# Filter bands in HBM: 16-row tap-major rows, and one transfer per group of four convolution steps

**Profiler page.** How to read it: one execution, slowest core, us unless ns; L and a number is a source line. 1 busy time by engine, 2 the same in 40 slices (tenths; PEclk the granted TensorE clock), 3 DMA queues, 4 the chain that set the end, 5 groups by cost and what they waited for, 6 DMA issues and landing times. The chain is left out here.

```text
span 948.0 us, 21180 instructions; the slowest of 8 cores (927.1 to 948.0 us)
## 1 busy us (share of the span) xinstructions
PE 582.6 (61%) x9250; PEld 367.3 (39%) x9250; DVE 389.7 (41%) x756; ACT 329.7 (35%) x425; POOL 256.7 (27%) x430
## 2 busy tenths in 40 slices
PE   0178597358975994772283483563656775656645
PEld 0044372234642542350162361542334543434535
DVE  3749857125844270351521713232322321432216
ACT  0101122485237044652273472242423531433110
POOL 4000001540213024753342543214141322531000
PEclk9998578578786886666597695876777878789879
DMA  8936307741392658526557557978888999899749
GB/s 268 281 85 223 133 1 239 174 132 37 89 281 75 115 159 198 149 85 142 94 161 176 146 166 209 300 263 268 249 279 238 303 309 292 275 291 310 276 95 289
DMA packets 142989, 186.22 MB, mean 196 GB/s; under 512 B 106608, under 2 KB 124784, under 8 KB 133552
## 3 DMA queue, kind: packets, MB, share of 16 engines
q1 hardware_dynamic: 133536, 85.16, 35.2%
q10 hardware_dynamic: 9360, 99.70, 31.8%
HBM read 152.32 MB, written 32.51 MB: 195 GB/s over the span
## 5 line engine op out<-in xcount | busy, mean ns | idle before, releaser
L327 PE MATMUL conv_ps<-xs,ws 128*32 128x256 f32 x2048 | 172.5, 490 | 73.7 <-issue 18.7
L284 ACT COPY xs<-xs 32x2512 f32<-32x2512 f32 x64 | 146.5, 2289 | 122.0 <-POOL xs L260 114.1
L303 DVE COPY xs<-xs 64x2504 f32<-64x2504 f32 x50 | 82.0, 1641 | 247.4 <-ACT xs L284 247.3
L327 PEld LDWEIGHTS conv_ps<-xs,ws 128*32 128x32 f32 x2048 | 74.4, 135 | 156.0 <-issue 94.6
L275 POOL TENSOR_TENSOR ws<-bands,ch_mask 128x256 f32<-128x256 f32 x128 | 90.3, 722 | 95.4 <-DMA bands<-band 95.4
L1453 PE MATMUL m_ps<-xt,xr 128*32 128x64 f32 x4224 | 83.1, 241 | 43.2 <-issue 40.9
L1453 PEld LDWEIGHTS m_ps<-xt,xr 128*32 128x32 f32 x4224 | 76.7, 125 | 55.0 <-issue 52.8
L252 POOL COPY xs<-rim 32x144 f32<-32x144 f32 x64 | 22.8, 356 | 261.8 <-DMA xs<-in_x_steps 261.8
L699 DVE BATCH_NORM_STATS2 stats<-xt 128x6 f32<-128x256 f32 x256 | 84.9, 410 | 20.7 <-DMA xt<-in_x_pix 20.7
L787 DVE STREAM_TRANSPOSE xt<-xt 128x1024 f32<-128x1024 f32 x64 | 73.0, 1206 | 0.0
L295 ACT ACTIVATE stage<-conv_ps,cbias 128x256 f32<-128x256 f32 x128 | 53.9, 474 | 38.4 <-PE conv_ps L327 37.5
(11 more groups left out here) (132 smaller groups left out, 668.9 us busy)
## 6 DMA issues: line engine op xcount, KB each, us to landing
xt<-in_wts ACTq DMA_DIRECT2D x31, 2048.0 KB, 11.4
xt<-in_x_pix ACTq DMA_DIRECT2D x11, 2048.0 KB, 13.3
xs<-in_x_steps SPq DMA_DIRECT2D x64, 315.0 KB, 5.5
y_rest<-stage SPq DMA_DIRECT2D x48, 256.0 KB, 5.5
xt<-in_x_pix SPq DMA_DIRECT2D x5, 2048.0 KB, 20.0
bands<-band SPq DMA_DIRECT2D x128, 64.0 KB, 4.3
spec<-xh SPq DMA_DIRECT2D x2, 2112.0 KB, 8.8
y_blk<-stage SPq DMA_DIRECT2D x16, 256.0 KB, 3.5
```

What stands on the lines that cost most here:

```text
L284: self.nc.scalar.copy(self.xs[QP:2 * QP, n % XR, :, 0:ERUN - 1], self.xs[0:QP, n % XR, :, 1:ERUN]).then_inc(self.copied, 1)
L303: self.nc.vector.tensor_copy(self.xs[2 * QP:4 * QP, n % XR, :, 0:ERUN - 2], self.xs[0:2 * QP, n % XR, :, 2:ERUN]).then_inc(self.shifted, 1)
L327: ins = self.nc.tensor.matmul(self.ps[n % 2][QP * q:QP * (q + 1), part], lhs, rhs, start=s == 0, stop=s == 1)
```

**Old kernel.**

| | us |
|---|---|
| three runs | 944.54, 945.27, 955.77 (median 945.27) |
| the profiled execution | 949.84 |
| its span, slowest core (core 3) | 948.0 |
| the other cores' spans | 927.1 to 940.3 |
| busy: PE / DVE / ACT / POOL | 582.6 / 389.7 / 329.7 / 256.7 |

**Computes.**

```python
# layer 0
x0    = group_norm(x)
key   = softmax(K_w @ x0 + K_b, over the 4096 pixels)       # 49 maps per image
fil   = x0 @ key^T                                          # (512 channels, 7, 7) per image
fil   = relu(layer_norm(conv0_w @ fil + conv0_b) * ln_w + ln_b)
fil   = conv1_w @ fil + conv1_b
x     = x + depthwise_conv7x7(x0, fil)                      # one filter per image and channel
# layer 1
x_ft  = fft2(group_norm(x))                                 # over the two 64-wide axes
out   = the weights1/weights2 products of the first and last 64 channels, zero elsewhere
x     = x + real(ifft2(out))
```

**Change tried.**

`band` is laid out the other way round: 16 rows (`j`, `c`), and in each row the pairs one after the other with 16 tap rows (BAND = 16, 128 B) each. The zeros behind a pair's taps are no longer stored: a window that is shifted by `e` tap rows reads on into the next pair, whose first nine tap rows are zero. So the windows of 32 neighbouring pairs are one run of 4,096 B, and a group is one transfer of 128 runs. Behind the last pair of images 0 and 1 a pad of 64 B of zeros is stored once, at the start. The store of an image is now two transfers, one per `t`, in runs of 128 B: 128 partitions x 16 rows = 2,048 runs each for images 0 and 1; for images 2 and 3, of which only block steps are convolved, 17 partitions x 16 rows = 272 runs each.

```diff
@@ -53,9 +53,9 @@
 HALVES = 2
 PAIRQ = QUADS * HALVES
 SLOTS = PCH * PAIRQ
-BAND = 3 * EROWS - 1
-PROW = JT * PCH * BAND * JW
-WIN = 2 * EROWS * JW
+BAND = 2 * EROWS
+WIN = BAND * JW
+BROWS = JT * PCH
 BLOCK_STEPS, REST_STEPS = FCH // SLOTS, REST // SLOTS
 GSTEPS = BLOCK_STEPS
 GPAIRS = GSTEPS * PAIRQ
@@ -185,6 +185,7 @@
         self.rims_set = sem("rims_set")
         self.cbias_set = sem("cbias_set")
         self.band_stored = sem("band_stored")
+        self.pad_stored = sem("pad_stored")
         self.bands_in = [sem(f"bands_in{i}") for i in range(BR)]
         self.edged = sem("edged")
         self.rimmed = sem("rimmed")
@@ -223,13 +224,13 @@
     def load_bands(self, sp, g):
 
         img, pair, _ = STEPS[ORDER[GSTEPS * g]]
-        sp.wait_ge(self.band_stored, 16 * (img + 1))
+        sp.wait_ge(self.pad_stored, 16)
+        sp.wait_ge(self.band_stored, 16 * TPAIRS * (img + 1))
         if g >= BR:
             sp.wait_ge(self.expanded, 2 * GSTEPS * (g - BR + 1))
-        for e in range(EROWS):
-            row = self.band[img, pair, JW * e:JW * e + WIN]
-            src = bass.AP(row.tensor, row.offset, [[BAND * JW, JT * PCH], [PROW, GPAIRS], [1, WIN]])
-            sp.dma_start(self.bands[e::EROWS, g % BR], src).then_inc(self.bands_in[g % BR], 16)
+        first = self.band[img, pair * WIN:(pair + 1) * WIN]
+        src = bass.AP(first.tensor, first.offset, [[PAIRN * WIN, BROWS], [JW, EROWS], [1, GPAIRS * WIN]])
+        sp.dma_start(self.bands[:, g % BR].rearrange("p q w -> p (q w)"), src).then_inc(self.bands_in[g % BR], 16)
 
     def wait_stores(self, eng, steps):
         for r in range(ST):
@@ -266,7 +267,7 @@
         g = n // GSTEPS
         if n >= WR:
             pool.wait_ge(self.step_done, n - WR + 1)
-        pool.wait_ge(self.bands_in[g % BR], 16 * EROWS * (g // BR + 1))
+        pool.wait_ge(self.bands_in[g % BR], 16 * (g // BR + 1))
         q0 = PAIRQ * (n % GSTEPS)
         shape = [P, PAIRQ * 2, PCH, EROWS]
         wins = self.bands[:, g % BR, q0:q0 + PAIRQ].rearrange("p q (s e o) -> p o (q s) e", s=2, o=JW)
@@ -503,8 +504,11 @@
 
             def band_out(b):
                 sp.wait_ge(p_band, TPAIRS * JW * (b + 1))
-                sp.dma_start(conv.band[b].rearrange("(p t) r -> p (t r)", t=TPAIRS), bandw[:].rearrange("p t j c u q -> p (t j c u q)")
-                             ).then_inc(conv.band_stored, 16)
+                rows = P if b < OWN else BLOCK_PAIRS // TPAIRS + 1
+                dst = conv.band[b, 0:BROWS * PAIRN * WIN].rearrange("(r p t w) -> t p r w", r=BROWS, t=TPAIRS, w=WIN)
+                for t in range(TPAIRS):
+                    sp.dma_start(dst[t, 0:rows], bandw[0:rows, t].rearrange("p j c u q -> p (j c) (u q)")
+                                 ).then_inc(conv.band_stored, 16)
 
             def bands_in(b):
 
@@ -540,6 +544,9 @@
                 load_x(sp, 0, slot)
             sp.wait_ge(x_in[NCH - 1], 16)
             load_x(sp, 1, kept_slot(1))
+            sp.wait_ge(bandw_clear, 1)
+            sp.dma_start(conv.band[0:OWN, BROWS * PAIRN * WIN:], bandw[0:OWN, 0, 0, 0, 0:EROWS, :].rearrange("p u q -> p (u q)")
+                         ).then_inc(conv.pad_stored, 16)
             sp.wait_ge(conv.xs_clear, 1)
             conv.upto("load", XR - 1, lambda m: conv.load(sp, m))
             schedule(step, pieces, SP_AT)
@@ -561,9 +568,9 @@
                 centre = filw[:, :, TAPS // 2:TAPS // 2 + 1]
                 nc.gpsimd.tensor_scalar(centre, centre, 1.0, None, ALU.add).then_inc(p_centre, 1)
                 if b:
-                    pool.wait_ge(conv.band_stored, 16 * b)
+                    pool.wait_ge(conv.band_stored, 16 * TPAIRS * b)
                 else:
-                    pool.wait_ge(bandw_clear, 1)
+                    pool.wait_ge(conv.pad_stored, 16)
                 pool.wait_ge(p_centre, b + 1)
                 rows = filw[:].rearrange("p (t c) (i j) -> p t j c i", c=PCH, j=K)
                 for t in range(TPAIRS):
@@ -1636,7 +1643,7 @@
     def scratch(name, shape):
         return nc.dram_tensor(name, shape, F32).ap()
 
-    band = scratch("band", [IMGS, PAIRN, PROW])
+    band = scratch("band", [IMGS, BROWS * PAIRN * WIN + WIN // 2])
     y_blk = scratch("y_blk", [IMGS, BLOCK_STEPS, HALVES, P, NB // HALVES])
     spec = scratch("spec", [IMGS // 2, P, 2, HALFK, KH * RI])
     cols = scratch("cols", [W, H, BO])
```

**Effect.** Faster: a run takes 4.2% less time than it did.

The changed kernel takes 910.79 us (median of 4 runs, 900.57 to 916.54). Four runs of the kernel before gave 947.93 us (944.54 to 955.77). The ratio is 0.9584 [0.9466, 0.9701]; the same kernel run twice more, in other company, gave 0.9627 [0.9588, 0.9666] and 0.9612 [0.9556, 0.9668]. So it is faster by some 37 us. In some executions the cores of one die run slower, at a lower granted clock: the times in us are medians of all executions, while the ratios and their intervals leave the slow ones out (two of six then remain for the repeat with 32 rows).

The account below looks back on a forecast made before the run. The prediction took SP, held by small band transfers whose short runs are caught beside big loads, as the bound. Its terms 15 + 3 + 3 + 10 + 8 + 4 + 13 = 56 us off 945.3 gave 890 us, range 864 to 929.

Parts of the forecast that it names:

- The one-by-one count: Beside a big load, the two queues alternate one small run for each 16 KB run (336 and 349 packets in 16 us).
- rivals 1 and 4: Small-write stores: 1, caught beside big loads, 919 us, chance 0.17; 4, slow on one engine, 982 at 80 ns, 0.06.
- Image 0: First band load: store mostly done before the big load, bands at 159 to 160; gain 15 us, bounds 0 and 18.
- Image 1: Bands some 15 us earlier but not waited for, next `xs` load released 20 us earlier; gain 3 us, bounds 0 and 8.
- Image 2: Store on one engine beside two weight loads, next `xs` load 6 us earlier; net gain 3 us, bounds -3 and 13.
- the case of 16 engines: Image 2's upper bound, 13 us: 17 partitions spread over 16 engines, saving TensorE's 9.96 us wait and part of the `xs` gain.
- Image 3 and the barrier: Three transfers instead of 24, first bands at about 442, `forward` begins at 450.5; gain 10 us, bounds 5 and 11.
- The second pair: In `forward`, image rows land at 509 to 510 instead of 518.79; gain 8 us, bounds 4 and 10.
- The spectrum's store: Stands behind 5.86 us of band loads, and `mix` waits for it at the barrier; gain 4 us, bounds 0 and 5.
- `mix`: Four groups save 8 us of engine time, three DMA holes 7 us; 13 of these 15 taken, bounds 5 and 25.
- Rival 2: `mix` and `forward` go by bytes, not runs: `mix`'s 13 us and the spectrum's 4 are lost; 906 us, chance 0.10.
- Rival 3: Little is on the path: time at image 0 and the barrier is given back in the copies' cadence; 935 us, chance 0.07.

Follow-up runs that it names:

- 32 rows: Changed kernel, but the stores of images 2 and 3 have 32 partitions instead of 17: 902.11 us, 0.9522 of the kernel before; again 909.79 us, 0.9534.
- runs of 2 KB: Changed kernel, but each band load reads 256 separate runs of 2 KB instead of 128 overlapping ones of 4 KB: 908.21 us, 0.9566 of the kernel before.
- the long store: Changed kernel, but every image's store is two transfers of 128 runs of 4 KB, giving other numbers: 897.55 us, 0.9509 of the kernel before.
- the block's rows first: Changed kernel, but the 32 block partitions are stored first, images 0 and 1's other 96 after the first band load: 896.7 us, 0.9455 of the kernel before.
- without the overlap: Changed kernel, but band loads read 128 separate runs of 4 KB on 4 KB boundaries, giving other numbers: 904.81 us, 0.9545 of the kernel before.
- The moved weights: Changed kernel, but SP loads weight slice 3 (2 MB) behind the first pair's column transforms instead of ahead: 909.89 us, 0.9618 of the kernel before.
- eight transfers of long runs: Changed kernel, but each group loads in eight transfers of 16 runs of 4 KB instead of one: 931.97 us, 0.9816 of the kernel before.
- both with late weights: Changed kernel with the 32 block partitions stored first and weight slice 3 loaded behind the first pair's columns: 899.38 us, 0.9484 of the kernel before.

**Why the prediction was right or wrong.**

**What bounds the kernel.** Right. SP's holds by short runs caught beside big ones were the cost, and they are gone. The one-by-one count, preferred to the Trainium skill's packets of 9 to 17 descriptors ("DMA: Bandwidth & Descriptors", queues, rings and completion order), held when it was tested by runs of 2 KB: 6.5 us for 8 more turns. The reason given for it was too weak, though. Two queues that gave packets of equal length would be counted alike too; it is the order of the single packets that decides.

**The store, and rivals 1 and 4.** A short run written costs no more than one read. The DMA queues of the changed kernel, from 143 to 149.7 us, hold the whole store of image 0:

```profile
q1 hardware_dynamic: 4128, 0.52, 55.8%
```

That is 0.558 x 6.7 us x 16 / 4,128 = 14.5 ns a run; the prediction took 21, and rival 4 needed 63. The loads came 6.5 us behind the store, the forecast 7. One engine for 17 partitions was right as well. The 12 us between store and load at image 3 were read as cover that makes it free, and they weren't quite: SP's next `xs` load was held 4.61 us. With 32 rows S3 to F is 25.9 and 26.2 instead of 27.0 (26.5 to 27.5), so that is worth a us at most.

**Image 0: predicted 15, measured 9.7.** The step that failed is "each 4 KB run takes turns with a 16 KB run, 1.06 us the two, 8.5 us for a group: bands at 159 to 160". The group took 15.2 us, from 149.72 to 164.94. The DMA queues from 149.7 to 155 us, and then from 155 to 164.5:

```profile
q10 hardware_dynamic: 78, 1.28, 87.2%
q1 hardware_dynamic: 1, 0.00, 0.6%
```

```profile
q10 hardware_dynamic: 147, 2.15, 73.7%
q1 hardware_dynamic: 143, 0.52, 23.7%
```

In the first 5.3 us one run of the bands comes through, against 78 big ones, five per engine. After that it is one by one, 147 and 143. The 143 are 128 runs and 15 of the packets that end the transfer, so there are nine turns of 1.1 us, where the prediction counted eight of 1.06. The turns were sized nearly right; left out were the ninth, 1 us, and above all the wait before the first. It isn't a matter of this core or of the 2.5 us between the two issues: in the three executions of the changed kernel it is 4.0 to 5.3 us on all cores, and with the long store and with the block's rows first it is 3.8 to 6.4 us wherever the load went out between 0.2 us ahead of the big one and 0.1 us behind it. With a lead of 0.3 to 0.7 us it was 1.4 us on six of seven cores, 2.9 on the other. What the engines do in that wait, beyond moving big runs, stays open.

**Image 1: predicted 3, measured 2.8; C0 to S1 loses 1.3.** Right within what the marks can tell; that the earlier `xs` load made it was not tried apart.

**Image 2: predicted 3, measured 2.8.** The number is luck: of its steps two failed, and they cancel. The 544 runs on one engine were to take turns with the 16 big runs of two weight loads, "in by 362 to 365, and the bands 3 us later". The store was instead through 7.7 us after its issue, its last run at 340.95, a us after the first of the weight loads (issued at 338.89) had started to move. Then the bands, issued 2.9 us behind that load, took 15.1 us and not 3. GpSimd's timelines, of before and then of after, and before's store in SP's:

```profile
363.51 1.18 POOL L275 TENSOR_TENSOR ws<-bands,ch_mask 128x256 f32<-128x256 f32 x2 [20.86 <-DMA bands<-band]
```

```profile
356.83 1.18 POOL L276 TENSOR_TENSOR ws<-bands,ch_mask 128x256 f32<-128x256 f32 x2 [19.28 <-DMA bands<-band]
```

```profile
339.17 0.34 SPq L506 DMA_DIRECT2D band<-bandw  x1
```

From the store's issue to the bands it is 24.3 us before and 22.8 after, so nearly nothing is won there, as forecast, but by another path. SP's next `xs` load comes 27.7 us behind the store instead of 32.8, 5 us earlier where 6 were forecast. With 32 rows the case of 16 engines was had: the bands go out ahead of the weights and are there after 6.7 us, and S2 to S3 is 9.7 us below the kernel before, against the upper bound of 13.

**Image 3 and the barrier: predicted 10, measured 6.4.** Failed at "the first bands land at about 442", 2.7 us after their issue. They landed 8.3 us after it (427.61 to 435.88), as before (439.28 to 448.08, 8.8 us), although the transfers are 3 instead of 24. The landing was worked out from the runs' busy time. Of the 8.3 us, 2.2 passed before the first run started, and then the runs of 4 KB took 0.31 us each in the mean, not 0.21, with no big load beside them. By the mean of the cores the bands are there after 7.2 us (three executions), with 32 rows after 6.4 and 6.9, without the overlap after 5.9. So the overlap is worth some 1.3 us here; the rest was not taken apart. The rest of the chain was right: from landing to the end of the shift 7.15 us, as before, and then `forward` (VectorE's timeline):

```profile
441.57 1.46 DVE L304 COPY xs<-xs 64x2504 f32<-64x2504 f32 x1 [10.65 <-ACT xs L285]
443.35 3.07 DVE L1113 BATCH_NORM_STATS2 st<-xt 128x6 f32<-128x512 f32 x5 [0.33 <-PEq L374]
```

**The second pair: predicted 8, measured 3.0.** Failed at "some 3.5 us to land, ... so its load can go" right behind. SP's queue waited 7.1 us for the landing of the last block (477.29 to 484.42), because a weight slice was issued 6 us ahead of it. Before, the 8.66 us of band loads lay over this wait; once they were gone it was what was late next. The prediction had named this landing as what is late next, with a price from a quieter place. The moved weights show this wait and also that its removal is worth nothing by itself.

**The spectrum's store: predicted 4, measured 3.0.** Right within what the marks can tell.

**`mix`: predicted 13, measured 12.2.** Right in size. The holes became smaller, but the sign "no hole" did not come true. Where the earlier trace rows has a share of 0.36 over 4 us, the lowest from 600 to 740 us is now 0.64 (windows, DMA's share the last but one number):

```profile
706.00:710.00 4.00, 4.00 (x154) 2.83 (x147) 2.04 (x2) 3.93 (x6) 0.00 (x0) 0.81 0.64 171
```

Summed from the packets' times, from 10 to 250 us after the load of `gw`, DMA's idle time is 22.0 us before and 14.9 after (means of the cores, after of three executions). That is the 7 us of holes of the sum. TensorE's wait behind a group is 6.56 us at most, against 9.57 in the earlier trace rows (its timeline):

```profile
673.20 1.11 PE L1482 MATMUL t_ps<-ident,yc 128*128 128x128 f32 x4 [6.56 <-DVE yc L1382]
```

Rival 2 fell with that, and since eight transfers of long runs win as much here as one, it is the runs' length, not the number of transfers.

**Rival 3** (time won is given back in the cadence) held in part, where something else was queued: the first step's gain in the version with the block's rows first, and the second pair's in both with late weights. In the changed kernel itself only 1.3 us came back, at C0 to S1; no stage behind it is longer than before.

So three prices were too good, all of them the time until a transfer lands: 5 us at image 0, 4 at the barrier, 5 at the second pair. At image 2 two such prices were wrong in opposite directions. The whole stayed inside 864 to 929 because the holds and `mix` were sized well.

**What to carry to other kernels.**

When many short runs become few long ones, the gain is in who is held behind them and who takes turns with them: count runs (and the packet that ends each transfer) against the big runs beside them, not bytes. For a transfer that someone waits for, take the landing time from a row with the same neighbours in the queues, since busy time, or a landing read in a quieter place, made it 4 to 6 us too short in three places here and 12 in a fourth; and when a hold goes, price the wait behind it in its own surroundings. Give a transfer a number of partitions that deals out over 16 engines, even if it must carry rows that nobody reads: 32 rows landed in 2.6 us where 17 took 7.7.

**What the runs showed of the hardware that was not expected.**

- A load issued 2.5 us behind a big one got one of its 128 runs through in 5.3 us, and then took turns one by one. Issued 0.3 us or more ahead of the big one, its first run started after 1.4 us on six of seven cores.
- The packet of 4 bytes that ends a transfer on an engine took a turn of its own beside a big load: 64 of 64 started as a 16 KB run ended.
- Reads of 4 KB that overlap, 8 bytes apart, took 0.28 us a run where separate ones took 0.21, both beside the same big load; the kernel without the overlap is 0.7 to 0.8% faster.
- Eight transfers of 16 runs cost 22 us more than one of 128 runs. From S0 to B it is 18 us, 14 of them in `prepare`: by end packets that take turns at image 0, by 0.6 us an issue at the barrier.
- Writes of 128 B to HBM took 14.5 ns a run and engine, as reads do; 544 of them on a single engine took 11 and 16 ns each, at images 2 and 3.
- The granted clock took part of core 3's gain. The same 128 logits matmuls took 7.12 us before and 8.67 after, and the two longest groups of matmuls behind them 9.31 and 11.91: 4.2 of the 4.7 us that this core loses from C0 to S1. The windows around them, first of before and then of after, show a granted clock (third number from the end) of 1.00, which is 2.4 GHz, and of 0.81, the mean of a stretch partly at 1.2 GHz. TensorE was busy all through both; why it was granted less was not tried:

```profile
228.30:235.40 7.10, 7.10 (x130) 2.78 (x130) 2.55 (x11) 1.49 (x2) 0.00 (x0) 1.00 0.01 2
```

```profile
217.00:226.00 9.00, 9.00 (x138) 3.38 (x130) 2.64 (x11) 1.49 (x2) 0.00 (x0) 0.81 0.01 2
```

Core 3 was 11.3 us early at C0 (166.27 against 177.53) and 6.6 at S1 (242.06 against 248.66), where the mean of the eight cores in the same executions was 9.2 early.
